# Eight products of the identity per half turn and a reordered addition in the clustering loop of a decoder kernel

## The chip, the cores and the metric

The kernel runs on one core of a Trainium2 chip. The metric is the device time of one execution in microseconds.

## The reference, cut to what matters

The kernel computes a two-layer decoder. The change touches one stage, the clustering of the second layer's attention: for 2 x 16 heads, 512 tokens each with 16 hash bits, ten turns of k-means with 25 clusters and L1 distances, and a last labelling.

```python
def _kmeans_l1(data, n_clusters, iters):
    cent0 = data[init_idx]
    def step(_, cent):
        dist = jnp.sum(jnp.abs(data[:, None, :] - cent[None, :, :]), axis=-1)
        lab = jnp.argmin(dist, axis=1)
        oh = (lab[:, None] == jnp.arange(n_clusters)[None, :]).astype(data.dtype)
        cnt = oh.sum(0)
        new = oh.T @ data / jnp.maximum(cnt, 1)[:, None]
        return jnp.where((cnt > 0)[:, None], new, cent)
    cent = jax.lax.fori_loop(0, iters, step, cent0)
    dist = jnp.sum(jnp.abs(data[:, None, :] - cent[None, :, :]), axis=-1)
    return jnp.argmin(dist, axis=1)
```

## The kernel before

A pass (half a turn) treats the 512 tokens of one batch row for all 16 heads, in four groups of 128 tokens; a turn has two passes, one for each batch row. For each group TensorE forms distances by 16 products of a 128x128 code with a 128x100 table, in two PSUM banks; ScalarE copies the late bank out, VectorE adds the two, takes a running minimum (floor) and marks the nearest clusters. TensorE sums the marked hashes and counts in bank 0, VectorE makes centroids of them, ScalarE lays these out with their complements (both), TensorE spreads them (pick), and VectorE adds two halves into the table of the next pass. So that the engines overlap, each pass works on one batch row while the centroids of the other are made: the centroids of the pass before come between group 0's floor and its marks, the next pass's table after group 1. TensorE waits for a pass's last marks before its last sums, and for ScalarE's layout before it spreads the centroids.

Of the kernel before, what the change touches and what calls it, by code (L numbers as in the profile page):

```python
# [8 lines left out]
ALU = mybir.AluOpType  # L9
# [864 lines left out]
TABLE = PAIRS * CL  # L874
# [121 lines left out]
def clus_tensor(pe, m):  # L996
# [53 lines left out]
    with pe.Fori(0, TURNS) as turn:  # L1050
        for odd in (1, 2):
            means_pass_tensor(pe, m, Pass(turn, odd))
# [27 lines left out]
def means_pick(pe, m, p):  # L1080

    A, s = m.A, m.sem
    pe.wait_ge(s("means_both"), p.count(1, 1))
    both = A["both"].rearrange("p (b n) -> p b n", b=B)[:, p.b]
    pick = A["pick_two"].rearrange("p (n c) -> p n c", n=4)
    for n in (2, 3, 0, 1):
        ins = pe.matmul(m.bank[1][:, n * PAIRS // 2 * CL:(n + 1) * PAIRS // 2 * CL], pick[:, n, :], both, start=True, stop=True)  # L1087
    ins.then_inc(s("means_spread"), 1)


def means_distances(pe, m, p, g):

    A, s = m.A, m.sem
    spread = A["spread"].rearrange("p (b pair n) -> p b pair n", b=B, pair=PAIRS)
    code = A["code"].rearrange("p (pair t) -> p pair t", pair=PAIRS)
    t = slice((p.b * GB + g) * P, (p.b * GB + g + 1) * P)
    if g == 0:
        pe.wait_ge(s("means_table"), p.count(1, 1))
    if p.turn is not None or p.n * GB + g >= RING:
        pe.wait_ge(s("means_added"), p.count(GB, g + 1 - p.behind(g)))  # L1100
    for late, signal in ((1, "means_late"), (0, "means_early")):
        out = m.bank[2 + 2 * p.place(g) + late]
        for four in range(QUADS):
            ins = pe.matmul(out[:, four * 4 * CL:(four + 1) * 4 * CL], code[:, 2 * four + late, t], spread[:, p.b, 2 * four + late, :],  # L1104
                            start=True, stop=True)
        ins.then_inc(s(signal), 1)


def means_sums(pe, m, p, g):

    A, s = m.A, m.sem
    hashes = A["hash"].bitcast(BF16).rearrange("p (g n) -> p g n", g=G)
    marks = A["marks"].bitcast(BF16).rearrange("p (g n) -> p g n", g=G)
    at = p.b * GB + g
    pe.wait_ge(s("means_marked"), p.count(GB, g + 1))
    for hg in range(HG):
        for j in range(4):
            two = hg * 4 + j
            out = m.bank[0][32 * j:32 * (j + 1), hg * 4 * MARKS:(hg + 1) * 4 * MARKS].rearrange("p (h what c) -> p what h c", h=2, what=2)
            for what in range(2):  # L1120
                lhsT = m.ones_b[:, 0:32] if what else hashes[:, at, 32 * two:32 * (two + 1)]
                ins = pe.matmul(out[:, what], lhsT, marks[:, at, 2 * two * MARKS:2 * (two + 1) * MARKS], start=(g == 0 and what == 0 and hg == 0), stop=(g == GB - 1),
                                skip_group_check=True)
    if g == GB - 1:
        ins.then_inc(s("means_summed"), 1)


def means_pass_tensor(pe, m, p):

    first, last = p.turn is None and p.n == 0, p.turn is None and p.n > 0  # L1130
    if not first:
        means_sums(pe, m, Pass(p.turn, p.n - 1), GB - 1)
    means_distances(pe, m, p, 1)
    means_distances(pe, m, p, 2)
    if not last:
        means_pick(pe, m, p.next())
        means_sums(pe, m, p, 0)
    means_distances(pe, m, p, 3)
    if not last:
        means_sums(pe, m, p, 1)  # L1140
        means_distances(pe, m, p.next(), 0)
        means_sums(pe, m, p, 2)
# [56 lines left out]
def means_table(dve, own, m, p):  # L1199

    A, s = m.A, m.sem
    early = m.bank[1][:, 0:TABLE].rearrange("p (late four c) -> p four late c", late=2, four=QUADS)
    later = A["later"].rearrange("p (b late four c) -> p b four late c", b=B, late=2, four=QUADS)[:, p.b]
    spread = A["spread"].rearrange("p (b four late j c) -> p b four late j c", b=B, four=QUADS, late=2, j=4)
    dve.wait_ge(s("means_bits"), p.count(1, 1))
    for j in range(4):
        r = slice(32 * j, 32 * (j + 1))
        ins = dve.tensor_tensor(spread[r, p.b, :, :, j, :], early[r], later[r], ALU.add)  # L1208
    ins.then_inc(s("means_table"), 1)


def means_add(dve, m, p, g):

    A, s = m.A, m.sem
    dist = A["dist"].rearrange("p (ring n) -> p ring n", ring=2)
    late = A["late"].rearrange("p (ring n) -> p ring n", ring=RING)
    dve.wait_ge(s("means_early"), p.count(GB, g + 1))
    dve.wait_ge(s("means_late_read"), p.count(GB, g + 1))
    dve.tensor_tensor(dist[:, g % 2], m.bank[2 + 2 * p.place(g)][:, 0:H * CL], late[:, p.place(g)], ALU.add  # L1219
                      ).then_inc(s("means_added"), 1)  # L1220


def means_floor(dve, m, p, g):

    A, s = m.A, m.sem
    dist = A["dist"].rearrange("p (ring n) -> p ring n", ring=2)
    floor = A["floor"].rearrange("p (ring n) -> p ring n", ring=2)
    dve.wait_ge(s("means_added"), p.count(GB, g + 1))
    dve.tensor_tensor_scan(floor[:, g % 2], A["restart"], dist[:, g % 2], 0.0, ALU.add, ALU.min).then_inc(s("means_floor"), 1)  # L1229


def means_mark(dve, m, p, g):

    A, s = m.A, m.sem
    marks = A["marks"].bitcast(BF16).rearrange("p (g h c) -> p g h c", g=G, h=H)
    floor = A["floor"].rearrange("p (ring h c) -> p ring h c", ring=2, h=H)[:, g % 2]
    dve.wait_ge(s("means_floor"), p.count(GB, g + 1))
    dve.tensor_tensor(marks[:, p.b * GB + g, :, 1:], floor, floor[:, :, CL - 1:CL].to_broadcast([P, H, CL]), ALU.is_gt  # L1238
                      ).then_inc(s("means_marked"), 1)


def means_centroids(dve, own, m, p):

    A, s = m.A, m.sem
    dve.wait_ge(s("means_first"), p.count(1, 1))
    raw = m.bank[0][:, 0:HG * 4 * MARKS].rearrange("p (hg h n) -> p h hg n", hg=HG, h=2)
    first, pref = (A[n].rearrange("p (hg n) -> p hg n", hg=HG) for n in ("first", "pref"))
    own(dve.scalar_tensor_tensor(out=pref, in0=raw[:, 1], scalar=A["half"][:, 1:2], in1=first, op0=ALU.mult, op1=ALU.add))
    pref = A["pref"].rearrange("p (hg what c) -> p hg what c", hg=HG, what=2)
    own(dve.tensor_tensor(A["sum_cnt"].rearrange("p (what hg c) -> p hg what c", what=2, hg=HG), pref[:, :, :, 0:CL],  # L1250
                          pref[:, :, :, 1:], ALU.subtract))
    cent = A["cent"].rearrange("p (b n) -> p b n", b=B)[:, p.b]
    dve.tensor_scalar(A["empty"], A["cnt"], 0.0, None, ALU.is_equal)
    own(dve.tensor_scalar(A["cnt"], A["cnt"], 1.0, None, ALU.max))
    own(dve.reciprocal(A["inv"], A["cnt"]))

    own(dve.scalar_tensor_tensor(out=A["gap"], in0=A["inv"], scalar=SPLIT, in1=A["inv"], op0=ALU.mult, op1=ALU.subtract))
    own(dve.scalar_tensor_tensor(out=A["top_inv"], in0=A["inv"], scalar=SPLIT, in1=A["gap"], op0=ALU.mult, op1=ALU.subtract))
    own(dve.tensor_tensor(A["low_inv"], A["top_inv"], A["cnt"], ALU.mult))
    dve.tensor_tensor(A["quo"], A["top_inv"], A["sum"], ALU.mult)  # L1260
    own(dve.scalar_tensor_tensor(out=A["low_inv"], in0=A["low_inv"], scalar=-1.0, in1=A["inv"], op0=ALU.add, op1=ALU.mult))
    dve.tensor_tensor(cent, cent, A["empty"], ALU.mult)
    own(dve.tensor_tensor(A["low_inv"], A["low_inv"], A["sum"], ALU.mult))
    own(dve.tensor_tensor(A["quo"], A["quo"], A["low_inv"], ALU.subtract))
    dve.tensor_tensor(cent, cent, A["quo"], ALU.add).then_inc(s("means_centroids"), 1)


def means_pass_vector(dve, own, m, p):

    first, last = p.turn is None and p.n == 0, p.turn is None and p.n > 0  # L1270
    for g in range(GB):
        if g == 2 and not last:
            means_table(dve, own, m, p.next())
        means_add(dve, m, p, g)
        means_floor(dve, m, p, g)
        if g == 0 and not first and not last:
            means_centroids(dve, own, m, Pass(p.turn, p.n - 1))
        means_mark(dve, m, p, g)
# [28 lines left out]
def clus_vector(dve, own, m):  # L1307
# [40 lines left out]
    with dve.Fori(0, TURNS) as turn:  # L1348
        own.enter(turn, MEANS_OWN)
        for odd in (1, 2):  # L1350
# [4 lines left out]
    clus_vector2(dve, own, m)  # L1355


MEANS_OWN = 2 * 10

# [1217 lines left out]
```

## Time and profile before

| | |
|---|---|
| time, median of 3 runs | 1457.47 us (1457.38 to 1458.06) |
| profiled execution | 1458.13 us, span 1456.4 us |
| granted clock, mean of the span | 0.773 |
| TensorE products, busy | 940.9 us (65%) |
| VectorE, busy | 952.9 us (65%) |
| ScalarE, busy | 396.6 us (27%) |
| distance products (L1104), busy, idle before | 227.8 us, 4.8 us |
| longest share of the chain that ended last | L1104, 9% |

The span is the profiled execution's stretch between its first and last instruction. The granted clock is the share of TensorE's full speed that the chip allowed: 1.00 is 2.4 GHz, 0.50 is 1.2 GHz. Busy times are averages over stages with different limits. The loop lies between about 545 and 836 us of the span.

### The profile page before, as it was taken

How to read it: one execution, taken by the hardware profiler on the slowest of the kernel's cores; microseconds unless marked ns; L12 is line 12 of the kernel's file. 1: busy time of each engine (PE TensorE's matmuls, PEld its weight loads, DVE VectorE, ACT ScalarE, POOL GpSimd, SP SyncE). 2: the span in 40 equal slices, each digit the busy share in tenths (PEclk: the TensorE clock that was granted, in tenths of full speed). 3: DMA queues.
4: the chain of work that ended last, by engine and by line, in shares of the span. 5: the costliest groups of instructions: out<-in, count | busy, mean ns of one | idle time of the engine just before them, and what ended most of it. 6: DMA issues, size and time to landing. Idle time of an engine off the chain costs nothing.

```text
span 1456.4 us, 16396 instructions
## 1 busy us (share of the span) xinstructions
PE 940.9 (65%) x5640; PEld 601.5 (41%) x5653; DVE 952.9 (65%) x2347; ACT 396.6 (27%) x805; POOL 159.0 (11%) x183
## 2 busy tenths in 40 slices
PE   5720552001423668888888855488888899999778
PEld 2310220001211367877887823332225355555445
DVE  3989853855467478898888889866635354444322
ACT  4300000000012112222222221146653555554212
POOL 3000212000002480000000050000001000000154
PEclk9865766555555767798778775599998999999789
DMA  3000002011000022000000041000007100000020
GB/s 115 1 0 0 0 0 23 0 24 21 1 1 0 1 59 29 0 0 0 0 0 0 1 60 27 15 0 1 1 0 216 7 1 1 0 1 0 4 68 16
DMA packets 37511, 25.28 MB, mean 17 GB/s; under 512 B 14287, under 2 KB 33423, under 8 KB 37331
## 3 DMA queue, kind: packets, MB, share of 16 engines
q1 hardware_dynamic: 36243, 23.05, 7.6%
q0 software_dynamic: 1216, 1.59, 0.4%
q8 instruction: 26, 0.43, 0.1%
q14 instruction: 26, 0.21, 0.1%
HBM read 17.71 MB, written 5.73 MB: 16 GB/s over the span
## 4 chain that ended last, share of the span: by engine, by line
PE 42%; DVE 36%; ACT 7%; issue 7%; POOL 3%; DMA 3%; another core or an unknown queue 1%; POOLq 0%; DVEq 0%; SPq 0%; ACTq 0%
PE banks L1104 9%; PE banks L1880 4%; PE banks L1536 2%; DVE arena L1229 2%; PE banks L1908 2%; PE banks L1475 2%; PE banks L1087 2%; DVE arena L632 2%; PE banks L2228 2%; DVE arena L396 2%; DVE arena L1679 2%; PE banks L1918 2%; DVE arena L1678 2%; PE banks L1519 2%; DVE arena L1219 1%
## 5 line engine op out<-in xcount | busy, mean ns | idle before, releaser
L1104 PE MATMUL banks<-arena 128*128 128x100 f32 x1408 | 227.8, 334 | 4.8 <-DVE arena L1219 2.9
L1104 PEld LDWEIGHTS banks<-arena 128*128 128x128 f32 x1408 | 216.0, 245 | 8.7 <-DVE arena L1208 4.1
L2023 DVE TENSOR_REDUCE arena<-banks 128x1 f32<-128x589 f32 x64 | 49.4, 772 | 112.2 <-PE banks L1881 112.1
L587 PE MATMUL banks<-arena 32*32 32x1 f32 x152 | 19.8, 197 | 135.9 <-DVE arena L671 135.9
L1708 DVE TENSOR_REDUCE arena<-banks 128x2 f32<-128x1024 f32 x64 | 76.1, 1222 | 39.1 <-PE banks L1475 39.1
L1229 DVE TENSOR_TENSOR_SCAN arena<-arena 128x400 f32<-128x400 f32 x88 | 89.9, 1022 | 3.0
L115 POOL TENSOR_TENSOR rstd<-rstd,minus_half 128x8 f32<-128x8 f32 x7 | 11.6, 1652 | 726.8 <-DVE rstd L103 551.3
L1152 ACT ACTIVATE arena<-banks 128x400 f32<-128x400 f32 x88 | 44.3, 503 | 158.4 <-PE banks L1104 157.1
L1628 ACT ACTIVATE arena<-banks 128x512 f32<-128x512 f32 x128 | 67.0, 606 | 36.4 <-PE banks L1519 25.7
L587 PEld LDWEIGHTS banks<-arena 32*32 32x32 f32 x152 | 13.4, 135 | 143.1 <-issue 110.8
L1880 PE MATMUL banks<-arena 128*128 128x512 f32 x128 | 68.1, 615 | 6.5 <-ACT arena L1949 5.5
L1908 PE MATMUL banks<-arena 128*128 128x512 f32 x128 | 67.5, 610 | 0.3 <-ACT arena L1949 0.3
L1971 ACT ACTIVATE arena<-banks,arena 128x589 f32<-128x589 f32 x64 | 48.1, 752 | 67.8 <-DVE arena L2024 65.8
L1949 ACT ACTIVATE arena<-banks 128x512 f32<-128x512 f32 (+1 forms) x102 | 59.9, 590 | 14.9 <-PE banks L1860 7.5
L1219 DVE TENSOR_TENSOR arena<-banks,arena 128x400 f32<-128x400 f32 x88 | 50.2, 570 | 15.8 <-PE banks L1104 15.2
L1918 PEld LDWEIGHTS banks<-ident,arena 128*128 128x128 f32 (+1 forms) x320 | 40.0, 145 | 36.3 <-issue 32.5
L1238 DVE TENSOR_TENSOR arena<-arena 128x400 bf16<-128x400 f32 x88 | 51.7, 588 | 2.3
L1918 PE MATMUL banks<-ident,arena 128*128 128x128 f32 (+1 forms) x320 | 48.5, 276 | 2.2 <-DVE arena L2032 2.2
L762 ACT ACTIVATE arena<-banks 128x1024 bf16<-128x1024 bf16 x1 | 1.0, 1025 | 178.8 <-PE banks L721 178.8
L1087 PE MATMUL banks<-arena 128*128 128x100 f32 x176 | 28.9, 316 | 29.2 <-ACT arena L1173 29.2
L268 PE MATMUL banks<-ident,arena 128*128 128x128 f32 x8 | 2.0, 428 | 64.6 <-DVEq L441 64.6
L1208 DVE TENSOR_TENSOR arena<-banks,arena 32x200 f32<-32x200 f32 x88 | 31.9, 362 | 16.2 <-ACT arena L1181 15.2
(458 smaller groups left out, 1922.1 us busy)
## 6 DMA issues: line engine op xcount, KB each, us to landing
w_m<-in_L_ffn_W_dram SPq DMA_DIRECT2D x2, 2048.0 KB, 11.7
arena<-in_L_ffn_W_dram SPq DMA_DIRECT2D x8, 256.0 KB, 5.3
clus_parts<-arena SPq DMA_DIRECT2D x1, 1536.0 KB, 5.2
w_m<-clus_parts SPq DMA_DIRECT2D x12, 128.0 KB
arena<-clus_parts SPq DMA_DIRECT2D x12, 128.0 KB
w_xWkv<-in_L_xattn_Wkv_dram SPq DMA_DIRECT2D x1, 1024.0 KB
arena<-moe_sorted SPq DMA_DIRECT2D x1, 967.5 KB, 5.9
moe_sorted<-arena SPq DMA_DIRECT2D x1, 960.0 KB, 9.2
```

The source lines that it names most:

```text
L1087: ins = pe.matmul(m.bank[1][:, n * PAIRS // 2 * CL:(n + 1) * PAIRS // 2 * CL], pick[:, n, :], both, start=True, stop=True)
L1104: ins = pe.matmul(out[:, four * 4 * CL:(four + 1) * 4 * CL], code[:, 2 * four + late, t], spread[:, p.b, 2 * four + late, :], start=True, ...
L1219: dve.tensor_tensor(dist[:, g % 2], m.bank[2 + 2 * p.place(g)][:, 0:H * CL], late[:, p.place(g)], ALU.add).then_inc(s("means_added"), 1)
L1229: dve.tensor_tensor_scan(floor[:, g % 2], A["restart"], dist[:, g % 2], 0.0, ALU.add, ALU.min).then_inc(s("means_floor"), 1)
L1238: dve.tensor_tensor(marks[:, p.b * GB + g, :, 1:], floor, floor[:, :, CL - 1:CL].to_broadcast([P, H, CL]), ALU.is_gt).then_inc(s("means_ma ...
L1628: act.activation(pT[:, (GB * quad + k) % 3, j, :], turned_bank(m, quad, 1 + r), ACT.Exp, scale=SM_SCALE).then_inc(s("clus_p"), 1)
L1708: dve.tensor_reduce(mx[:, quad % 2, 2 * half:2 * half + 2, j], m.banks[:, 2 * (n % 2):2 * (n % 2) + 2, :], AX.X, ALU.max).then_inc(s("clus ...
L1880: pe.matmul(bank[2 * (u % 2)], q, A["latT"][:, b * N:(b + 1) * N], start=True, stop=True)
L1908: ins = pe.matmul(bank[6 + b], v[:, b * GB + k, h, :], A["pT"][:, k * N:(k + 1) * N], start=(h == 0 and k == 0), stop=False)
L1918: ins = pe.transpose(to[:, g * P:(g + 1) * P], A["p"][:, c:c + rows], m.ident[:, :])
L1949: act.activation(out, bank[4 + r % 2][0:rows, 0:cols], ACT.Identity if bias else ACT.Copy, **bias).then_inc(s("perc_ring_read"), 1)
L2023: own(dve.tensor_reduce(A["max"][:, u:u + 1], flat[u % 2], AX.X, ALU.max))
```

## The change

TensorE gets five products of the identity ahead of a pass's wait for the last marks and three ahead of its wait for the centroids' layout, each 128x128 by 128x100 in f32, written to columns of bank 1 that nothing reads. VectorE does group 2's addition of distances before it adds the table. In the centroids, the test for empty clusters and its product with the old centroid become one operation, with a wait for its own end, in place of two operations.

```diff
+def means_warm(pe, m, n):
+
+    for _ in range(n):
+        pe.matmul(m.bank[1][:, 2 * TABLE:2 * TABLE + 100], m.ident[:, :], m.ident[:, 0:100], start=True, stop=True)
+
+
 def means_pass_tensor(pe, m, p):
 
     first, last = p.turn is None and p.n == 0, p.turn is None and p.n > 0
     if not first:
+        means_warm(pe, m, 5)
         means_sums(pe, m, Pass(p.turn, p.n - 1), GB - 1)
     means_distances(pe, m, p, 1)
     means_distances(pe, m, p, 2)
     if not last:
+        means_warm(pe, m, 3)
         means_pick(pe, m, p.next())
         means_sums(pe, m, p, 0)
     means_distances(pe, m, p, 3)
...
-    dve.tensor_scalar(A["empty"], A["cnt"], 0.0, None, ALU.is_equal)
+    own(dve.scalar_tensor_tensor(out=A["empty"], in0=A["cnt"], scalar=0.0, in1=cent, op0=ALU.is_equal, op1=ALU.mult))
     own(dve.tensor_scalar(A["cnt"], A["cnt"], 1.0, None, ALU.max))
...
-    dve.tensor_tensor(cent, cent, A["empty"], ALU.mult)
     own(dve.tensor_tensor(A["low_inv"], A["low_inv"], A["sum"], ALU.mult))
     own(dve.tensor_tensor(A["quo"], A["quo"], A["low_inv"], ALU.subtract))
-    dve.tensor_tensor(cent, cent, A["quo"], ALU.add).then_inc(s("means_centroids"), 1)
+    dve.tensor_tensor(cent, A["empty"], A["quo"], ALU.add).then_inc(s("means_centroids"), 1)
...
     for g in range(GB):
+        means_add(dve, m, p, g)
         if g == 2 and not last:
             means_table(dve, own, m, p.next())
-        means_add(dve, m, p, g)
         means_floor(dve, m, p, g)
...
-MEANS_OWN = 2 * 10
+MEANS_OWN = 2 * 11
```

## Rows read from the trace of the kernel before

**Rows 1.** Timeline, one loop pass: start us, us, engine, line, operation, [idle before <-releaser].

```profile
614.33 0.22 PE L1122 MATMUL banks<-arena 128*32 128x52 bf16 x4 [1.73 <-DVE arena L1238]
...
614.55 5.45 PE L1104 MATMUL banks<-arena 128*128 128x100 f32 x32
...
620.59 1.14 PE L1087 MATMUL banks<-arena 128*128 128x100 f32 x8 [0.59 <-ACT arena L1173]
...
622.13 1.49 DVE L1208 TENSOR_TENSOR arena<-banks,arena 32x200 f32<-32x200 f32 x4 [0.44 <-ACT arena L1181]
...
624.28 2.03 PE L1104 MATMUL banks<-arena 128*128 128x100 f32 x16 [0.15 <-DVE arena L1219]
```

**Rows 2.** Windows: stretch, us, busy us (x) of PE, PEld, DVE, ACT, POOL, granted clock, DMA.

```profile
732.00:733.00 1.00, 0.00 (x0) 0.00 (x0) 0.93 (x5) 0.29 (x2) 0.00 (x0) 1.00 0.00 0
...
734.00:735.00 1.00, 1.00 (x8) 1.00 (x7) 0.97 (x2) 0.00 (x0) 0.00 (x0) 0.69 0.00 0
```

**Rows 3.** Line L1160, once in each loop pass, from 545 us on: min/median/max ns, starts.

```profile
L1160 ACT ACTIVATE arena<-banks,arena x19: 347/347/348, 556.4 to 816.1; 128x104 f32<-128x104 f32 x19
```

## The prediction

> In the clustering loop one pass is a ring through all three engines, and VectorE is its tightest part. In an undisturbed pass VectorE works without a gap except for the 0.44 us before the table's additions, while TensorE waits 1.73 us for the fourth group's marks and 0.59 us for the new centroids [rows 1]. That pass lasts 13.7 us, the mean over the loop is (816.1 - 556.4) / 18 = 14.43 us [rows 3]. The difference comes from the granted clock: after an idle stretch it falls to half (0.69 in the mixed slice, after a slice with no product) [rows 2]; behind the 1.73 us wait 32 distance products take 5.45 us, where at the 2.03 us for 16 of a full clock they would take 4.06 [rows 1]. Sometimes low stretches line up and a pass becomes PE-bound.
>
> The change moves the third addition into the 0.44 us gap, so an undisturbed pass falls to about 13.7 - 0.44 = 13.27 us; in the centroids one operation goes and one gains a wait, about even. The eight products cost 0.127 us each at full clock, 0.64 and 0.38 us, all inside the waits; they leave about 1.0 us idle before the marks. With a full clock the distances end 1.4 us sooner, so the wait for the centroids grows to about 1.7, and 1.3 after three products. Whether 1.3 us is short enough is open: 0.59 did not lower the clock, 1.73 did.
>
> If the clock holds everywhere, 20 passes gain 1.16 us each, 23 us. I take some low stretches as remaining and forecast 13.5 us a pass, a gain of about 19 us: 1439 us.
>
> The strongest way to the other side: the clock still falls, each product then costs about twice as much, and eight of them add up to 2 us to a PE-bound pass; if half the passes pay 1 us net, the time is about 1467 us.

## The result and the profile after

The kernel with the change took 1442.12 us (median of 6 runs, 1438.50 to 1443.12), the kernel before beside it 1457.53 us: a ratio of 0.9895 (95% interval 0.9878 to 0.9912), 15.4 us less. The profiled span is 1441.0 us.

Timeline of a loop pass after the change; each row answers to one of [rows 1], and the identity products (L1131) are new. Start us, us, engine, line, operation, [idle before <-releaser].

```profile
633.01 0.22 PE L1122 MATMUL banks<-arena 128*32 128x52 bf16 x4 [0.31 <-DVE arena L1246]
633.23 3.81 PE L1104 MATMUL banks<-arena 128*128 128x100 f32 x32
...
636.88 0.83 PE L1131 MATMUL banks<-ident 128*128 128x100 f32 x6
...
638.88 1.14 PE L1087 MATMUL banks<-arena 128*128 128x100 f32 x8 [1.16 <-ACT arena L1181]
...
640.79 1.48 DVE L1216 TENSOR_TENSOR arena<-banks,arena 32x200 f32<-32x200 f32 x4
...
644.85 1.33 PE L1131 MATMUL banks<-ident 128*128 128x100 f32 x10 [0.21 <-issue]
```

TensorE's wait for the marks is 0.31 us instead of 1.73, the distances behind it take 3.81 us instead of 5.45, and the gap ahead of the table (L1216) is gone. The wait for the centroids' layout has become longer, 1.16 instead of 0.59 us, although 0.83 us of products now lie ahead of it: the full clock ends the distances earlier. Three products leave six records in the trace, five leave ten. So do the others: the 32 records of L1104 are 16 products, eight for each of two groups, and not 16 for each as the description of the kernel before has it.

The passes themselves, by the starts of the line that runs once in each (answers to [rows 3], then three single starts from the timeline):

```profile
L1168 ACT ACTIVATE arena<-banks,arena x19: 347/348/348, 553.9 to 800.1; 128x104 f32<-128x104 f32 x19
```

```profile
633.39 0.35 ACT L1168 ACTIVATE arena<-banks,arena 128x104 f32<-128x104 f32 x1 [2.55 <-PE banks L1122]
...
646.58 0.35 ACT L1168 ACTIVATE arena<-banks,arena 128x104 f32<-128x104 f32 x1 [2.50 <-PE banks L1122]
...
663.59 0.35 ACT L1168 ACTIVATE arena<-banks,arena 128x104 f32<-128x104 f32 x1 [4.23 <-PE banks L1122]
```

The mean pass is (800.1 - 553.9) / 18 = 13.68 us instead of 14.43. Undisturbed passes, away from the long ones, last 13.18 to 13.33 us instead of 13.70 to 13.79. Of the 18 spaces between starts, 10 were over 14 us before (up to 15.94); after, two are, 17.01 and 16.98 us. Windows of the first of these two (columns as in [rows 2]: us, busy PE, PEld, DVE, ACT, POOL, granted clock, DMA):

```profile
651.00:652.00 1.00, 0.00 (x0) 0.00 (x0) 1.00 (x3) 0.88 (x4) 0.00 (x0) 1.00 0.00 0
...
654.00:655.00 1.00, 1.00 (x8) 1.00 (x7) 0.97 (x4) 0.05 (x1) 0.00 (x0) 0.59 0.00 0
...
662.00:663.00 1.00, 1.00 (x6) 0.96 (x5) 0.15 (x1) 0.00 (x0) 0.00 (x0) 0.50 0.00 0
```

It begins with a TensorE slice that is empty in the wait for the layout; in the slice from 654 us the clock falls (0.59, a mixture of full and half), and in the one from 662 us it is at half and VectorE has almost nothing to do (0.15 busy). In the first pass of the loop, by the starts on either side, the kernel before took 556.36 - 536.45 = 19.91 us and the kernel after 553.94 - 536.83 = 17.11 us. Over the stretch that the loop fills in both kernels the mean granted clock went from 0.80 to 0.95, first the kernel before, then the one after:

```profile
540.00:800.00 260.00, 220.01 (x2433) 206.19 (x2432) 229.94 (x537) 63.96 (x178) 4.89 (x3) 0.80 0.05 5
```

```profile
540.00:800.00 260.00, 232.44 (x2875) 216.19 (x2874) 240.58 (x548) 68.82 (x188) 3.43 (x2) 0.95 0.05 5
```

### The profile page after: what moved, and what is told of

The parts are those of the page before. It is cut to its first block, busy times and chain, and to the rows that moved or that the text cites. A ratio compares the mean times of both kernels' runs of the same rounds, so it can differ in the third digit from the quotient of the medians.

```text
span 1441.0 us, 17091 instructions
## 1 busy us (share of the span) xinstructions
PE 943.1 (65%) x5989; PEld 599.4 (42%) x5989; DVE 949.8 (66%) x2327; ACT 397.9 (28%) x805; POOL 158.9 (11%) x183
## 3 DMA queue, kind: packets, MB, share of 16 engines
q0 software_dynamic: 1216, 1.59, 0.4%
## 4 chain that ended last, share of the span: by engine, by line
DVE 43%; PE 36%; issue 8%; ACT 6%; POOL 3%; DMA 3%; DVEq 0%; POOLq 0%; SPq 0%; ACTq 0%
DVE arena L1237 4%; PE banks L1887 4%; DVE arena L1227 3%; PE banks L1104 3%; PE banks L1543 2%; PE banks L1915 2%; PE banks L1482 2%; DVE arena L632 2%; PE banks L1526 2%; DVE arena L1216 2%; PE banks L2235 2%; DVE arena L396 2%; DVE arena L1686 2%; PE banks L1925 2%; DVE arena L1685 2%
## 5 line engine op out<-in xcount | busy, mean ns | idle before, releaser
L1104 PE MATMUL banks<-arena 128*128 128x100 f32 x1408 | 187.9, 294 | 3.5 <-DVE arena L1216 3.5
L1104 PEld LDWEIGHTS banks<-arena 128*128 128x128 f32 x1408 | 176.8, 206 | 7.1 <-DVE arena L1216 3.9
L1160 ACT ACTIVATE arena<-banks 128x400 f32<-128x400 f32 x88 | 44.3, 503 | 121.6 <-PE banks L1104 121.6
L1131 PE MATMUL banks<-ident 128*128 128x100 f32 x336 | 49.1, 292 | 1.7 <-issue 1.7
L1131 PEld LDWEIGHTS banks<-ident 128*128 128x128 f32 x336 | 43.8, 204 | 3.1 <-issue 2.5
```

The source lines that it names most:

```text
L1131: pe.matmul(m.bank[1][:, 2 * TABLE:2 * TABLE + 100], m.ident[:, :], m.ident[:, 0:100], start=True, stop=True)
```

## The experiments

**The eight products alone** (addition and centroids as before).

```diff
+        means_warm(pe, m, 5)
         means_sums(pe, m, Pass(p.turn, p.n - 1), GB - 1)
...
+        means_warm(pe, m, 3)
         means_pick(pe, m, p.next())
```

> The eight products alone; the addition and the centroids stay as before. Theory 1 (the products hold TensorE's clock, and a full clock by itself also closes VectorE's 0.44 us gap, since the second group's distances then end before the centroids do and ScalarE's layout no longer queues behind its copy of them): undisturbed passes of 13.2 to 13.35 us, granted clock 1.00 in most of the loop, a gap ahead of the table under 0.1 us, and 1440 to 1446 us, all or nearly all of the gain. Rival (the moved addition is what shortens the undisturbed pass from 13.75 to 13.24 us; the products only spare slow passes): undisturbed passes stay at 13.7 us and the gap at 0.44, the time is 1449 to 1453 us.

Measured: 1445.83 us, ratio 0.9906 (0.9878 to 0.9935). Timeline of an undisturbed pass:

```profile
725.25 0.22 PE L1122 MATMUL banks<-arena 128*32 128x52 bf16 x4 [0.43 <-DVE arena L1246]
...
725.47 3.82 PE L1104 MATMUL banks<-arena 128*128 128x100 f32 x32
...
732.64 1.49 DVE L1216 TENSOR_TENSOR arena<-banks,arena 32x200 f32<-32x200 f32 x4
```

The gap ahead of the table is closed without moving anything; undisturbed passes last 13.29 to 13.43 us. The rival falls. Four passes are longer, 14.39 to 15.98 us; in each the clock fell behind a wait of 1.22 or 1.23 us for the layout, and the pass behind it took 12.70 or 12.71 us, so that the mean pass is 13.59 us. The interval overlaps that of the whole change.

**The moved addition and the fused operation alone** (no products).

```diff
-        means_warm(pe, m, 5)
         means_sums(pe, m, Pass(p.turn, p.n - 1), GB - 1)
...
-        means_warm(pe, m, 3)
         means_pick(pe, m, p.next())
```

> The moved addition and the fused centroid operations alone, without the eight products. Theory 1: the clock goes on falling to half behind TensorE's waits of over 1.2 us, undisturbed passes come down to 13.25 to 13.4 us because the addition fills VectorE's gap, but slow passes of 15 to 17 us stay as frequent as before (about 9 of 19), and the time is 1447 to 1456 us. Rival (order): 1440 to 1447 us, about all of the gain, the clock as low as before but off the path.

Measured: 1455.26 us, ratio 0.9987 (0.9960 to 1.0015): no gain that can be told from none. Timeline of one of its long passes:

```profile
742.08 3.81 PE L1104 MATMUL banks<-arena 128*128 128x100 f32 x32
...
747.82 2.03 PE L1087 MATMUL banks<-arena 128*128 128x100 f32 x8 [1.92 <-ACT arena L1179]
...
750.08 3.74 PE L1104 MATMUL banks<-arena 128*128 128x100 f32 x16
...
757.83 0.58 DVE L1225 TENSOR_TENSOR arena<-banks,arena 128x400 f32<-128x400 f32 x1 [1.76 <-PE banks L1104]
```

Its undisturbed passes last 13.20 to 13.28 us, as short as with the whole change. But behind a wait of 1.92 us for the layout the spread (L1087) runs at half speed, 2.03 us instead of 1.14, so do the next distances, and VectorE waits 1.76 us for them; this pass lasts 16.06 us. Five passes of 15.5 us and more use up what the short ones save (mean 14.28 us). Theory 1 holds in the main, and the rival falls. But the clock does not fall behind every wait of over 1.2 us: four waits of 1.84 to 1.93 us for the layout were followed by a full clock, seven of 1.59 to 1.98 us by half.

**Seven products instead of three** ahead of the spread, five ahead of the last sums as in the change.

```diff
-        means_warm(pe, m, 3)
+        means_warm(pe, m, 7)
```

> As after the change, but seven products instead of three ahead of the wait for the centroids' layout, 4 x 0.254 = 1.0 us more at full clock, so that 0.2 us of the 1.25 us wait is left. Theory 1 (the three passes of 17 us that remain come from the clock falling behind that wait): granted clock 1.00 throughout the loop, no pass over 13.5 us, mean pass 13.25 us, 1432 to 1436 us. Rival (the remaining slow passes have another cause, or more products only load TensorE): passes of 17 us or more remain, each now longer by the 8 records more at half clock (2 us), 1441 to 1450 us.

Measured: 1440.61 us (1437.04 to 1445.46), ratio 0.9872 (0.9820 to 0.9924). Behind the first two passes of the loop (24.42 and 15.62 us) the wait is cut as expected and the long passes are gone, 17 passes in a row of 13.07 to 13.29 us; but the time is not 1432 to 1436 us, and its interval overlaps that of the change. Timeline, a late pass, then the first pass of the loop:

```profile
632.65 1.14 PE L1087 MATMUL banks<-arena 128*128 128x100 f32 x8 [0.35 <-ACT arena L1181]
```

```profile
534.28 0.35 ACT L1168 ACTIVATE arena<-banks,arena 128x104 f32<-128x104 f32 x1 [2.58 <-PE banks L1122]
...
545.66 2.03 PE L1087 MATMUL banks<-arena 128*128 128x100 f32 x8 [6.16 <-ACT arena L1181]
...
555.87 2.46 PE L1131 MATMUL banks<-ident 128*128 128x100 f32 x10
...
558.70 0.35 ACT L1168 ACTIVATE arena<-banks,arena 128x104 f32<-128x104 f32 x1 [4.23 <-PE banks L1122]
```

The first pass took 558.70 - 534.28 = 24.4 us, against 17.1 after the change: around a wait of 6.16 us the clock fell to half and stayed there for about 20 us (windows at 0.50 from 545 to 564 us), in which the five products cost 2.46 us. What the loop gained the entrance lost. Theory 1 holds for the passes and missed the entrance.

**Five products only.**

```diff
-        means_warm(pe, m, 3)
         means_pick(pe, m, p.next())
```

> As after the change, but without the three products ahead of the wait for the centroids' layout; the five ahead of the last sums stay. Theory 1: that wait grows from 1.25 to about 2.0 us, as long as the 1.95 us behind which the clock fell before, so low stretches come in most passes, with passes of 15 to 17 us among them, 1447 to 1460 us. Rival (only the wait for the marks costs clock; the three products do nothing): clock and passes as after the change, 1440 to 1444 us.

Measured: 1467.49 us, ratio 1.0061 (1.0026 to 1.0096), slower than the kernel before and beyond the range of Theory 1; the rival falls. Timeline of a long pass:

```profile
626.01 0.35 ACT L1167 ACTIVATE arena<-banks,arena 128x104 f32<-128x104 f32 x1 [2.50 <-PE banks L1122]
...
631.59 1.63 PE L1087 MATMUL banks<-arena 128*128 128x100 f32 x8 [1.92 <-ACT arena L1180]
...
641.41 2.46 PE L1131 MATMUL banks<-ident 128*128 128x100 f32 x10
...
644.24 0.35 ACT L1167 ACTIVATE arena<-banks,arena 128x104 f32<-128x104 f32 x1 [4.23 <-PE banks L1122]
```

Nothing shortens the 1.92 us, the clock falls, and in the low stretch the five products hold TensorE for 2.46 us on the path: 18.23 us for this pass. So Theory 1 had the wait right and left out what the five cost at half clock.

**Three products only.**

```diff
-        means_warm(pe, m, 5)
         means_sums(pe, m, Pass(p.turn, p.n - 1), GB - 1)
```

> As after the change, but without the five products ahead of the last sums; the three ahead of the wait for the centroids' layout stay. Theory (the clock is held only if both waits are shortened; five alone left the other wait at 1.4 to 2.0 us and the kernel slower than before): the wait for the marks grows from 0.3 to about 0.3 + 5 x 0.254 = 1.5 us, the clock falls behind it in most passes, passes of 15 us and more remain, 1448 to 1462 us. Rival (the wait for the centroids is the one that matters, the five are superfluous): granted clock near 1.00 over most of the loop, passes of 13.2 us, 1438 to 1445 us.

Measured: 1437.41 us (1435.39 to 1439.98), ratio 0.9850 (0.9801 to 0.9899). The theory that both waits must be shortened falls. Timeline of two passes:

```profile
597.82 0.22 PE L1122 MATMUL banks<-arena 128*32 128x52 bf16 x4 [1.55 <-DVE arena L1245]
598.04 3.81 PE L1104 MATMUL banks<-arena 128*128 128x100 f32 x32
...
603.78 1.14 PE L1087 MATMUL banks<-arena 128*128 128x100 f32 x8 [1.26 <-ACT arena L1180]
...
678.80 5.44 PE L1104 MATMUL banks<-arena 128*128 128x100 f32 x32
...
678.96 0.35 ACT L1167 ACTIVATE arena<-banks,arena 128x104 f32<-128x104 f32 x1 [2.50 <-PE banks L1122]
...
692.25 0.35 ACT L1167 ACTIVATE arena<-banks,arena 128x104 f32<-128x104 f32 x1 [2.19 <-PE banks L1122]
```

The wait for the marks is 1.55 us as forecast, but the clock mostly holds behind it (3.81 us). Where it does fall, as at 678.80 us (5.44 us), the pass still lasts 692.25 - 678.96 = 13.29 us: VectorE works on the centroids meanwhile. Two passes behind the loop's first are longer, 14.13 and 14.60 us; in the second all 32 distance records ran at half clock, 6.96 us. The mean pass is 13.37 us.

**The three products alone on the kernel before.**

```diff
+        means_warm(pe, m, 3)
         means_pick(pe, m, p.next())
```

> The kernel before plus only the three products ahead of the wait for the centroids' layout; no five, no moved addition, no fused operations. Theory (the slow passes start where the clock falls behind that wait of 1.7 to 1.95 us, and three products bring it to 1.0 to 1.25): passes of 15 us and more all but vanish, undisturbed passes 13.3 to 13.75 us, 1438 to 1447 us, most of the gain. Rival (the moved addition is needed with them: without it the clock falls behind the marks' wait in every pass, the distances end late and the three products then push the table's spread back by 0.1 to 0.2 us): passes of 13.75 to 13.9 us and slow ones among them, 1449 to 1458 us.

Measured: 1443.14 us, ratio 0.9927 (0.9904 to 0.9951). The time is in the theory's range and the rival falls: 11 of 18 passes last 13.30 to 13.39 us. But the passes over 15 us did not all but vanish: they are four, all close to 15.1 us, where the kernel before had five. Timeline:

```profile
640.20 3.81 PE L1104 MATMUL banks<-arena 128*128 128x100 f32 x32
...
645.84 1.14 PE L1087 MATMUL banks<-arena 128*128 128x100 f32 x8 [1.15 <-ACT arena L1180]
...
693.55 7.07 PE L1104 MATMUL banks<-arena 128*128 128x100 f32 x32
```

In three of the long ones all 32 distance records ran at half clock, 7.04 to 7.07 us, more than VectorE's work on the centroids covers; the fourth, behind the loop's first pass, follows a wait of 1.45 us for the layout. It is the only one of the 18 in which the clock fell behind that wait, which in the kernel before it did in seven; that part of the theory holds.

## Why the prediction was right, and which of its steps failed

The prediction was 1439 us (1430 to 1455); measured were 1442.12 us. The direction, the size and the place (the clock in the loop) were right: 15.4 us less than before where about 19 were forecast. The way there was not in three points: what a product costs, how the wait for the layout comes out, and which of the two waits matters. That the size came out all the same is in part luck, as the points below say.

**Main cause.** Three products of the identity ahead of the spread of the centroids make most of the gain. Put alone into the kernel before, they gave a ratio of 0.9927 (0.9904 to 0.9951). With them and the VectorE changes (the moved addition and the fused operation), without the other five, the kernel took 1437.41 us (0.9850, 0.9801 to 0.9899), no worse than with the whole change (0.9895). The VectorE changes alone gave nothing that can be told from none (0.9987, 0.9960 to 1.0015); with the five products added to them, and not the three, the kernel was slower than before (1.0061, 1.0026 to 1.0096). This is how a long pass began in the kernel before (its timeline; the last row is the start of the pass that follows):

```profile
728.00 3.82 PE L1104 MATMUL banks<-arena 128*128 128x100 f32 x32
...
728.17 0.35 ACT L1160 ACTIVATE arena<-banks,arena 128x104 f32<-128x104 f32 x1 [1.57 <-PE banks L1122]
...
733.76 1.49 PE L1087 MATMUL banks<-arena 128*128 128x100 f32 x8 [1.95 <-ACT arena L1173]
...
735.49 3.74 PE L1104 MATMUL banks<-arena 128*128 128x100 f32 x16
...
744.06 0.35 ACT L1160 ACTIVATE arena<-banks,arena 128x104 f32<-128x104 f32 x1 [2.03 <-PE banks L1122]
```

With a full clock the distances ended early (3.82 us), TensorE then waited 1.95 us for the layout, and the clock fell just where the spread and the next distances feed VectorE: 16 records took 3.74 us instead of 2.03, and the pass 15.89 us instead of 13.7. The traces, one of each kernel, show what the three do. Of the 18 passes behind the loop's first, the clock fell behind the layout's wait in seven in the kernel before, in seven with the VectorE changes alone and in seven with the five products added to those. With the three it did so in one (alone), in none (with the VectorE changes), in four (all eight products without the VectorE changes) and in two (the whole change). The three bring the wait mostly to 1.0 to 1.3 us, and behind a wait of that length the clock held in 48 of 54 cases. The Trainium skill, "TensorE: Matmul & The Clock Gate", section "What's actually happening", says that a monitor of how busy TensorE has been gates its clock between 1.2 and 2.4 GHz; the traces agree in showing stretches at 0.50 and at 1.00, and 1 us slices between the two (0.59 from 654 us after the change) where the clock changes.

Point by point:

- *An undisturbed pass falls to 13.27 us by closing VectorE's gap of 0.44 us.* Right: 13.18 to 13.33 us were measured. But the reason was only half told. The moved addition closes the gap without products (13.20 to 13.28 us), and a full clock closes it without the moved addition (13.29 to 13.43 us), because ScalarE's copy of the second group then no longer holds up the layout. Timeline of ScalarE, the copy and the first operation of the layout, in the kernel before, where VectorE's next operation behind the centroids starts at 619.00 us, and with the eight products alone, where it starts at 729.92 us:

```profile
619.14 0.50 ACT L1152 ACTIVATE arena<-banks 128x400 f32<-128x400 f32 x1 [2.32 <-PE banks L1104]
619.54 0.23 ACT L1172 ACTIVATE arena<-arena 64x50 f32<-64x50 f32 x1
```

```profile
728.43 0.50 ACT L1160 ACTIVATE arena<-banks 128x400 f32<-128x400 f32 x1 [1.28 <-PE banks L1104]
...
730.04 0.25 ACT L1180 ACTIVATE arena<-arena 64x50 f32<-64x50 f32 x1 [1.10 <-DVE arena L1273]
```

For this gap the two remedies pay once. Added to the three products alone, the VectorE changes did pay: the mean pass was 13.37 us with both and 13.77 with the three alone, and the intervals of their ratios (0.9801 to 0.9899 and 0.9904 to 0.9951, each beside its own runs of the kernel before) do not meet. Where the distances behind the marks still ran partly at half clock, passes with the moved addition lasted 13.29 and 13.30 us and those without it 13.70 and 13.79.

- *A product costs 0.127 us, so five take 0.64 us and three 0.38.* Wrong by a factor of two, the mis-sized term. The prediction divided 2.03 us by 16 records, but an f32 product leaves two records, so the 16 are eight products; five took 1.33 us and three 0.83. They therefore left 0.31 us of the marks' wait, not 1.0.
- *The wait for the layout grows to 1.7 us and 1.3 are left.* 1.16 to 1.25 us were left in most passes, but by luck, since two errors cancelled: the wait grew to about 2.0 us (1.16 + 0.83), as the prediction's own 0.59 + 1.4 would have given, and the products took more of it.
- *Whether 1.3 us is short enough is open.* It is nearly: of 17 such waits in the loop two were followed by half a clock, each in a pass of 17 us. With seven products in place of the three the wait was 0.16 to 0.37 us and no long pass came in the last 17. But the length of the wait does not decide alone. Two waits of the kernel after (its timeline; the first is in the first pass of the loop):

```profile
546.25 1.14 PE L1087 MATMUL banks<-arena 128*128 128x100 f32 x8 [2.78 <-ACT arena L1181]
...
547.54 2.03 PE L1104 MATMUL banks<-arena 128*128 128x100 f32 x16
...
652.15 1.14 PE L1087 MATMUL banks<-arena 128*128 128x100 f32 x8 [1.25 <-ACT arena L1181]
...
653.44 3.10 PE L1104 MATMUL banks<-arena 128*128 128x100 f32 x16
```

Behind 2.78 us the clock held, behind 1.25 us it fell. What else decides stays open.

- *Both waits lower the clock, and both matter.* This unsaid step failed. Half a clock behind the marks lies under VectorE's 3.3 us on the centroids and, with the addition moved, is mostly free: without the five products, distances of 5.44 us stood in a pass of 13.29. Where all of them ran at half clock the pass did grow (6.96 us, a pass of 14.60). In the kernel before such a dip went with the gap of 0.44 us. Half a clock behind the layout is on the path. The prediction gave as its evidence the 5.45 us behind the marks, a dip that cost little, and a slice at 734 us that in fact lies behind the layout's wait of 1.95 us; it did not tell the two apart.
- *Mean pass 13.5 us.* 13.68 us. How many low stretches would remain was a choice between 13.27 and 14.43 and not worked out, so that it came close is luck too. The 18 spaces between starts gained 18 x 0.75 = 13.5 us of the 15.4; the first pass of the loop, which the prediction counted as one like the others, gained 19.91 - 17.11 = 2.8 us in the two traces, and the rest of the span lost a little.
- *The way to the other side: the clock falls all the same and the products cost twice as much, 1467 us.* It did not happen here, but the kernel with the VectorE changes and the five products, without the three, shows its mechanism: 2.46 us for the five at half clock, a pass of 18.23 us. That its time was 1467.49 us is chance: the prediction's sum had eight products in it.

Left open: whether the five products cost anything in the changed kernel. 0.9850 without them and 0.9895 with them have overlapping intervals and the two were not run beside each other. One sign against them: the six waits of 1.0 to 1.3 us behind which the clock fell were all in the two kernels that have the five (6 of 30 such waits); in the two without them it was none of 24, and the mean pass without them was 13.37 us against 13.68. These counts, too, come from one trace of each kernel. The fused operation was not tried by itself; from the first operation of the centroids to the marks behind them VectorE takes 634.38 to 637.70 = 3.32 us with it, and 615.70 to 619.00 = 3.30 us before.

## What to carry to other kernels

When idle time lowers TensorE's clock, ask of each wait what runs behind it: here filler work was worth its place ahead of the wait whose followers feed the busy engine, and ahead of the other alone it made things worse, since a clock held there ends the work early and lengthens the wait that matters. Before you price filler, count how many records one such product leaves in the trace. Two changes that close the same gap pay for it once; run each alone, and each beside the other, before keeping both.

## What the runs showed of the hardware

The first pass of the loop takes 17 to 24 us in every kernel here. In it some small VectorE operations last up to ten times as long as later, while GpSimd casts (timeline of the kernel after, VectorE and GpSimd; the last row is the same line in a later pass):

```profile
535.49 8.01 POOL L993 CAST w_m<-blk 32x2048 bf16<-32x2048 f32 x4 [0.17 <-POOL w_m L989]
...
539.68 1.91 DVE L1262 TENSOR_SCALAR arena<-arena 128x50 f32<-128x50 f32 x1
...
635.26 0.19 DVE L1262 TENSOR_SCALAR arena<-arena 128x50 f32<-128x50 f32 x1
```

The Trainium skill, "SBUF — State Buffer", section "Terms", says that the two engines share a port pair which one of them holds for a whole instruction. The rows agree: four casts take 8.01 us, about 2 us each, and VectorE's operation lasts up to about that long. Not every operation is slowed: the reciprocal in the same stretch took 0.47 us, as it does later. With seven products ahead of the spread and five ahead of the marks, TensorE waited 6.16 us for the layout in this stretch and its clock was at half from there on; that the casts brought this about is a reading of the traces and not shown, since no run took the casts away.
